# Attention and feed-forward on eight cores: projection in rows with a mean column, batch 0 taken to its feed-forward first, and every engine's order rewritten

## The chip, the cores and the metric

The kernel runs on all 8 cores of one Trainium2 chip (two dies of four cores). The input has 16 batches; each core works on two of them, called batch 0 and batch 1 below, and reads all the weights. No core talks to another. The metric is the device time of the slowest core, in microseconds (us).

## What is computed

```python
def xattn(q, k, v, Wc, bc):      # 16 heads of 16, in 4 groups of 4 heads that share k and v (64 wide)
    scores = jnp.einsum('bghsd,bgtd->bghst', qh, kh) * scale
    probs = jax.nn.softmax(scores, axis=-1)
    out = jnp.einsum('bghst,bgtd->bghsd', probs, vh)
    return out @ Wc.T + bc       # Wc is 256 x 256

def ffn(xt, ...):                # 128 experts, top 4, mixed from 8 bases of 128
    probs = jax.nn.softmax(xt @ w_router, axis=-1)
    topk_p, topk_idx = jax.lax.top_k(probs, 4)
    topk_w = topk_p / (jnp.sum(topk_p, axis=-1, keepdims=True) + 1e-8)
    basis = jax.nn.silu(gate) * up          # gate = xt @ w_gate, up = xt @ w_up: 256 x 1024 each
    mix = p / (jnp.sum(p, axis=-1, keepdims=True) + 1e-8)   # p from the amplitudes
    # out: every chosen expert mixes the bases, goes through w_down, weighted by topk_w * expert_scale
    shared = jax.nn.silu(xt @ shared_w_gate) * (xt @ shared_w_up) @ shared_w_down
    return out + shared

x = x + xattn(layernorm(x), ctx, ctx, Wc, bc)     # x: 16 x 128 x 256, ctx: 16 x 128 x 64
x = x + ffn(layernorm(x), ...)
```

## The kernel before

A batch is 128 rows (one per partition) by 256 columns. The program is written engine by engine: each engine has its own list of operations in a fixed order, and waits on semaphores where it needs another's result. An engine takes nothing out of order, so whatever stands behind a waiting operation waits too. Names of operations below are the small functions of the kernel, with (batch, half) behind them.

**Precision.** Products that must be exact to float32 are made from splits: a tensor is rounded (`_hi`) and the rest of it kept (`_lo`), and three products hi*hi, hi*lo, lo*hi are added. `wide` (L864) is such a triple, over one 128-row half c of the contraction, for 512 output columns. Each batch has four wide products `gate` and `up` (halves 0 and 1), and `shared_in`, each for c = 0 and 1; batch 1's last `up` is made as two quarters of 256 columns. The weights are split on the chip: `weight_hi` on POOL (L364, pieces 0 and 1) or ACT (L576, pieces 2, 3, 4), `weight_lo` on POOL (L370, one c at a time) or, for piece 4, on DVE (L1085). The pieces are 0: gate half 0, 1: up half 0, 2: gate half 1, 3: up half 1, 4: the shared weights.

**Start.** PE first runs 18 bf16 matmuls on constants (`keep_warm`, L694). It then makes the mean of the projection's rows (`mean_projection`, L701), from which ACT, POOL and PE make a centred and transposed projection `wcT_c` (`evacuate_wbar` L480, `center_projection` L352, `transpose_projection` L709, `evacuate_wcT` L486). DVE takes the statistics of x, POOL the inverse root (L334), and q is laid out in 64-wide blocks of parts (`q_hi`, `q_lo`, `q_again`).

**Attention.** Per batch and half: PE transposes q (`transpose_q`, L730) and k (L718), makes the scores once to get each row's maximum (`max_scores`, L743), DVE reduces them (`maxima`, L1093), PE transposes q again with the maximum in it (`transpose_q_max`, L757), makes the scores (L772), ACT takes the exponentials (L532), PE multiplies with the values (L791), ACT and PE bring them to rows (L543, L799), DVE divides (L1098, L1103), PE and ACT transpose again (L805, L547).

**Projection and second norm.** `seed_y` (L815) puts the centred x with bias, transposed, into a bank, and `project` (L822) adds the projected attention, transposed. `y_hi` (ACT, L551) and `y_lo` (DVE, L1126) split it; `transpose_x1` (L832, L833) brings the two parts back to rows, from which come the variance (DVE L1133, L1137, L1141; POOL `rsqrt2`, L413) and the residual (`residual`, ACT L571). The row's mean comes from DVE (`weigh_attn` L1113, `mean_of_residual` L1120).

**Feed-forward.** `route` (L844) makes the logits, `copy_logits` scales them by `rstd2` (L590), DVE finds the best (`best_logits`, `negate_top`, `mark_four`), ACT takes their exponentials (L595), DVE and PE turn them into eight coefficients (`choose`, `transpose_chosen`, `mix_experts`, `weigh`). ACT takes the tanh of the gates, scaled by `rstd2` (L606, L612), DVE multiplies (`gate` L1191, `basis` L1205). POOL adds the bases up (`sum_to_four`, ... ); for batch 1 it adds the first six (`add_45`, `add_most`) and PE adds `most` and the last two (L924, L928). `down_shared` (L940) and `down_mixed` (L945) make the output, DVE adds the residual (`output`, L1225), SyncE stores it.

**What sets the order.** On SP all loads are issued in the order x batch 0, context, projection, x batch 1, bias, pieces 0, 1, 2, 3, router, piece 4, the rest. On PE the wide products of batch 0 begin when its y is there and stand between the remaining operations of batch 1's attention.

## Time and profile before

| | us |
|---|---|
| median of 3 runs | 52.93 (52.89 to 53.55) |
| the profiled execution | 52.83 |
| its span, slowest core (core 5) | 50.6 |
| spans of the eight cores | 48.9 to 50.6 |
| busy on the page's core: PE | 43.1 (85%) |
| DVE | 32.3 (64%) |
| POOL | 31.6 (62%) |
| ACT | 28.9 (57%) |
| loads and stores, moved in all | 4.19 MB |

The span runs from a core's first instruction to its last; the 2.2 us beside it, up to 52.83, are outside every core's program. Times are given from the span's start. Busy time of PE is counted from an instruction's start to its modelled end, and neighbouring matmuls overlap, so the pace of PE is read from the distance between starts or from the chain's pieces, not from one instruction's duration. One float32 matmul of the program is two records in the trace; a float32 transpose or a product of rounded operands is one.

### The profile page before, as it was taken

How to read it: one execution, taken by the hardware profiler on the slowest of the kernel's cores; microseconds unless marked ns; L12 is line 12 of the kernel's file. 1: busy time of each engine (PE TensorE's matmuls, PEld its weight loads, DVE VectorE, ACT ScalarE, POOL GpSimd, SP SyncE). 2: the span in 40 equal slices, each digit the busy share in tenths (PEclk: the TensorE clock that was granted, in tenths of full speed). 3: DMA queues.
4: the chain of work that ended last, by engine and by line, in shares of the span. 5: the costliest groups of instructions: out<-in, count | busy, mean ns of one | idle time of the engine just before them, and what ended most of it. 6: DMA issues, size and time to landing. Idle time of an engine off the chain costs nothing.

```text
span 50.5 us, 992 instructions; the slowest of 8 cores (48.9 to 50.6 us)
## 1 busy us (share of the span) xinstructions
PE 43.1 (85%) x281; PEld 34.3 (68%) x281; DVE 32.3 (64%) x124; ACT 28.9 (57%) x68; POOL 31.6 (62%) x43
## 2 busy tenths in 40 slices
PE   3997199986997999179999999999999999899800
PEld 3773188955874959077588896898868888699500
DVE  2986540699899294500868975790999995963020
ACT  4802803497795989999989667393226503760200
POOL 3204700953799999999992999996000599886000
PEclk9999999999999999999999999999999999999999
DMA  0436589979997992000000000000000000000302
GB/s 0 130 88 178 144 177 185 105 144 230 387 372 197 356 317 77 0 0 0 6 0 0 0 0 0 0 0 13 0 0 0 0 0 0 0 0 0 104 13 91
DMA packets 3876, 4.19 MB, mean 83 GB/s; under 512 B 800, under 2 KB 2848, under 8 KB 3872
## 3 DMA queue, kind: packets, MB, share of 16 engines
q1 hardware_dynamic: 3872, 4.14, 30.8%
q8 instruction: 2, 0.03, 0.2%
q14 instruction: 2, 0.02, 0.1%
HBM read 3.88 MB, written 0.26 MB: 82 GB/s over the span
## 4 chain that ended last, share of the span: by engine, by line
PE 74%; DVE 8%; issue 7%; ACT 5%; ACTq 0%
PE bank L864 26%; PE bank L694 8%; PE bank L791 4%; PE bank L701 4%; PE bank L772 4%; PE bank L822 4%; PE bank L743 3%; PE bank L730 3%; PE bank L940 3%; PE bank L844 2%; DVE q_parts L1093 2%; PE bank L945 2%; PE bank L832 1%; DVE qT L1080 1%; PE bank L799 1%
## 5 line engine op out<-in xcount | busy, mean ns | idle before, releaser
L370 POOL TENSOR_TENSOR w_lo<-w_all,w_hi 128x512 fp32r<-128x512 f32 x8 | 11.4, 1439 | 0.2
L864 PE MATMUL bank<-w_hi,yT_hi 128*128 128x512 f32 (+1 forms) x22 | 9.1, 414 | 0.0
L864 PE MATMUL bank<-w_lo,yT_hi 128*128 128x512 f32 (+1 forms) x22 | 8.2, 374 | 0.0
L864 PE MATMUL bank<-w_hi,yT_lo 128*128 128x512 f32 (+1 forms) x22 | 8.2, 374 | 0.0
L1093 DVE TENSOR_REDUCE q_parts<-bank 128x4 fp32r<-128x512 f32 x8 | 5.3, 683 | 1.1 <-PE bank L743 1.1
L1205 DVE SCALAR_TENSOR_TENSOR bases<-bank,coeff,gated 128x128 f32<-128x128 f32 x16 | 4.7, 341 | 0.6 <-PE bank L864 0.5
L864 PEld LDWEIGHTS bank<-w_hi,yT_lo 128*128 128x128 f32 x22 | 4.1, 188 | 0.8
L694 PE MATMUL bank<-const-bfloat16-1.0 128*128 128x256 bf16 x18 | 4.0, 418 | 0.8 <-PEq L1374 0.8
L772 PE MATMUL bank<-q_maxT,kT 128*128 128x256 f32 x16 | 3.4, 312 | 1.4 <-ACT q_maxT L521 1.4
L864 PEld LDWEIGHTS bank<-w_hi,yT_hi 128*128 128x128 f32 x22 | 4.2, 191 | 0.5
L864 PEld LDWEIGHTS bank<-w_lo,yT_hi 128*128 128x128 f32 x22 | 4.2, 189 | 0.5
L418 POOL TENSOR_TENSOR sum<-bases 128x512 f32<-128x512 f32 x1 | 1.3, 1299 | 4.9 <-DVE bases L1205 4.9
L532 ACT ACTIVATE probs<-bank 128x512 f32<-128x512 f32 x7 | 4.1, 599 | 0.2
L772 PEld LDWEIGHTS bank<-q_maxT,kT 128*128 128x128 f32 x16 | 2.3, 190 | 2.4 <-ACT q_maxT L521 2.0
L606 ACT ACTIVATE tanh_g<-bank,rstd 128x512 f32<-128x512 f32 x4 | 2.8, 688 | 1.9 <-PE bank L864 1.8
L364 POOL TENSOR_TENSOR w_hi<-w_all,const-float32-1.0 128x1024 fp32r<-128x1024 f32 x2 | 3.8, 1898 | 0.0
L694 PEld LDWEIGHTS bank<-const-bfloat16-1.0 128*128 128x128 bf16 x18 | 2.6, 147 | 1.7 <-issue 0.7
L743 PE MATMUL bank<-kT,qT 128*128 128x256 f32 x16 | 3.6, 313 | 0.0
L701 PE MATMUL bank<-wc_sb,average 128*128 128x256 f32 x4 | 2.0, 667 | 1.4 <-issue 1.4
L576 ACT ACTIVATE w_hi<-w_all 128x1024 fp32r<-128x1024 f32 x3 | 3.1, 1050 | 0.0
L352 POOL TENSOR_TENSOR wc_c<-wc_sb,wbar 128x256 f32<-128x256 f32 x2 | 1.4, 735 | 2.4 <-ACT wbar L480 2.4
L334 POOL TENSOR_TENSOR rstd<-var_eps,neg_half 128x1 f32<-128x1 f32 x2 | 1.2, 582 | 2.7 <-DVE var_eps L1050 2.7
(147 smaller groups left out, 112.6 us busy)
## 6 DMA issues: line engine op xcount, KB each, us to landing
w_all<-in_L_ffn_w_gate SPq DMA_DIRECT2D x2, 512.0 KB, 9.3
w_all<-in_L_ffn_w_up SPq DMA_DIRECT2D x2, 512.0 KB, 10.9
rows<-in_x SPq DMA_DIRECT2D x2, 128.0 KB, 3.4
wc_sb<-in_L_xattn_Wc SPq DMA_DIRECT2D x1, 256.0 KB, 4.4
w_all<-in_L_ffn_shared_w_gate SPq DMA_DIRECT2D x1, 256.0 KB, 9.6
w_all<-in_L_ffn_shared_w_up SPq DMA_DIRECT2D x1, 256.0 KB, 9.6
down_sb<-in_L_ffn_shared_w_down SPq DMA_DIRECT2D x1, 256.0 KB, 7.7
out<-out_sb SPq DMA_DIRECT2D x2, 128.0 KB, 1.7
```

The source lines that it names most:

```text
L364: nc.gpsimd.tensor_tensor(piece(w_hi, i), piece(w_all, i), nc.const_aps.tensor(1.0, [P, KC, W], F32), ALU.mult).then_inc(w_hi_done[i], 1)
L370: nc.gpsimd.tensor_tensor(piece(w_lo, i)[:, c, :], piece(w_all, i)[:, c, :], f32(piece(w_hi, i)[:, c, :]), ALU.subtract).then_inc(w_lo_don ...
L532: nc.scalar.activation(probs[n][v][:, :, :].rearrange("t x s -> t (x s)"), ps_score[v % 2][:, :], ACT.Exp, scale=SCORE_SCALE).then_inc(pro ...
L576: nc.scalar.activation(piece(w_hi, i), piece(w_all, i), ACT.Copy).then_inc(w_hi_done[i], 1)
L606: nc.scalar.activation(tanh_g[half][n][:, :], ffn_bank(n, "gate", half)[:, :], ACT.Tanh, scale=rstd2[n][:, 1:2]).then_inc(tanh_done[n], 1)
L694: nc.tensor.matmul(dst[:, 0:W // 2], ones[:, 0:P], ones[:, 0:W // 2], start=True, stop=True)
L701: t = nc.tensor.matmul(ps_w[:, 0:D], average[:, :], wc_sb[:, m, :], start=(m == 0), stop=(m == KC - 1))
L743: t = nc.tensor.matmul(ps_max[p][:, 2 * T * j:2 * T * (j + 1)], qT[n][:, h, 2 * p + j, :], kT[:, n, p, :, :].rearrange("r a t -> r (a t)") ...
L772: t = nc.tensor.matmul(ps_score[p][:, 2 * S * a:2 * S * (a + 1)], kT[:, n, p, a, :], q_maxT[n][:, h, 2 * p:2 * p + 2, :].rearrange("r j s ...
L864: t = nc.tensor.matmul(ffn_bank(n, what, half)[:, 0:width], l[n][:, c, :], r[:, c, col:col + width], start=(c == 0 and i == 0), stop=(c == ...
L1093: nc.vector.tensor_reduce(places[:, p, :, :, 3 * DH], ps_max[p][:, :].rearrange("s (j a t) -> s j a t", a=2, t=T), AX.X, ALU.max).then_inc ...
L1205: nc.vector.scalar_tensor_tensor(out=bases[n][:, k, :], in0=src, scalar=coeff[n][:, k:k + 1], in1=gated[half][n][:, i * I:(i + 1) * I], op ...
```

## The change

**Projection.** The mean of the projection's rows is no longer made ahead. The projection is transposed as loaded; DVE sums each row of the transposed matrix (`sum_projection`), turns the sum into minus the mean (`negate_projection_mean`), which is stored as a 257th column of `wcT_c` and added as a bias by ACT when it copies the matrix out (two copies of 256 columns). `project` now gives rows, not a transposed result: one matmul of 257 columns per half, of which the last is minus the mean of the attention's part. DVE adds the centred x with bias (`add_projection`) and makes the row's mean (`mean_of_residual`); `transpose_y`, two float32 transposes, stands in place of the four matmuls of `transpose_x1`. `seed_y`, `weigh_attn`, `residual`, `evacuate_wbar`, `center_projection` and `center_bias` go; the bias is loaded as one row, spread to all partitions by one PE matmul (`broadcast_bias`), and `add_bias` moves from POOL to DVE. The statistics are taken from y in SBUF.

**Norm and routing.** `copy_logits` no longer scales, so no longer waits for `rstd2`; the scale is in `negate_top` and `exp_logits`, which wait for it now. `route` waits for `y_hi` and `y_lo` instead of the residual. `variance2` is three small operations instead of one. `output` adds the mean.

**Attention's layout.** The q blocks are ordered so that a half h holds two groups whole, and pairs p are of heads within it; the operations are as many and as wide. The two half-width first evacuations of `q_maxT` and first exponentials become whole ones. For batch 1 `q_lo` is one subtraction from a normalised copy that ACT makes (`normalize_second`).

**Splits.** POOL rounds pieces 0 and 2, ACT 4, 1 and 3. The lower part of piece 4 moves from DVE (one operation of 1024 columns) to POOL (two of 512).

**Sum of bases.** POOL adds only batch 1's first four; PE adds that sum and bases 4 to 7 (five float32 matmuls in place of three).

**Orders.** All five lists are rewritten; the banks of shared, mixed and output results move with them.

```diff
+            load_weights(0, w_gate, 0)
+            load_weights(2, w_gate, 1)
             sp.dma_start(router_sb[:, :, :], w_router.rearrange("(c p) n -> p c n", p=P)).then_inc(router_loaded, 16)
+            load_weights(1, w_up, 0)
+            load_weights(3, w_up, 1)
...
+                act.wait_ge(wc_mean_done, KC)
+                for c in range(KC):
+                    nc.scalar.activation(wcT_c[:, c, 0:D], ps_w[:, c * D:(c + 1) * D], ACT.Identity,
+                                         bias=wcT_c[:, c, D:D + 1]).then_inc(wcT_done, 1)
...
                 act.wait_ge(route_ps, n + 1)
-                act.wait_ge(rstd2_done, n + 1)
-                nc.scalar.activation(logits[n][:, 0:E], ps_route[n][:, LOG:LOG + E], ACT.Copy,
-                                     scale=rstd2[n][:, 0:1]).then_inc(logits_done, 1)
+                nc.scalar.activation(logits[n][:, 0:E], ps_route[n][:, LOG:LOG + E], ACT.Copy).then_inc(logits_done, 1)
 
             def exp_logits(n):
                 act.wait_ge(neg_top_done, n + 1)
                 nc.scalar.activation(ps_route[n][:, EXP:EXP + E], logits[n][:, 0:E], ACT.Exp, bias=neg_top[n][:, 0:1],
-                                     accum_out=exp_sum[n][:, 0:1]).then_inc(exp_done, 1)
+                                     scale=rstd2[n][:, 0:1], accum_out=exp_sum[n][:, 0:1]).then_inc(exp_done, 1)
...
+            def broadcast_bias():
+
+                pe.wait_ge(bias_loaded, 16)
+                nc.tensor.matmul(ps_w[:, 0:D], nc.const_aps.tensor(1.0, [1, P], F32), bias_row[:, :], start=True, stop=True
+                                 ).then_inc(bias_ps, 1)
+
+            def transpose_projection():
                 pe.wait_ge(wc_loaded, 16)
-                pe.wait_ge(consts_made, CONSTS)
-                for m in range(KC):
-                    t = nc.tensor.matmul(ps_w[:, 0:D], average[:, :], wc_sb[:, m, :], start=(m == 0), stop=(m == KC - 1))
-                t.then_inc(wbar_ps, 1)
-
-            def transpose_projection():
-                pe.wait_ge(wc_c_done, KC)
-                pe.wait_ge(wbar_done, 1)
+                pe.wait_ge(bias_mean_done, 1)
+                pe.wait_ge(xcb_done, 2)
                 for c in range(KC):
                     for m in range(KC):
                         t = nc.tensor.transpose(ps_w[:, c * D + m * P:c * D + (m + 1) * P],
-                                                wc_c[:, m, c * P:(c + 1) * P], ident_f[:, :])
+                                                wc_sb[:, m, c * P:(c + 1) * P], ident_f[:, :])
...
             def project(n, p):
+
                 pe.wait_ge(attnT_done[n], p + 1)
-                pe.wait_ge(wcT_done, 1)
-                for c in range(KC):
-                    t = nc.tensor.matmul(ps_y[n][:, c * S:(c + 1) * S], wcT_c[:, p, c * P:(c + 1) * P], attnT[n][:, p, :],
-                                         start=False, stop=(p == 1 and c == KC - 1), skip_group_check=True)
+                pe.wait_ge(wcT_done, KC)
+                if p == 0:
+                    if n == 0:
+                        pe.wait_ge(qT_done[1][1], 2)
+                    else:
+                        pe.wait_ge(q_max_done[1], 4)
+                t = nc.tensor.matmul(ps_y[n][:, 0:D + 1], attnT[n][:, p, :], wcT_c[:, p, :], start=(p == 0), stop=(p == 1))
                 if p == 1:
                     t.then_inc(y_ps, 1)
 
-            def transpose_x1(n):
-                pe.wait_ge(y_hi_done, n + 1)
-                pe.wait_ge(y_lo_done, n + 1)
+            def transpose_y(n):
+                pe.wait_ge(y_done, n + 1)
+                pe.wait_ge(x1_mean_done, n + 1)
                 for c in range(KC):
-                    at = ps_x1[n][:, c * P:(c + 1) * P]
-                    nc.tensor.matmul(at, yT_hi[n][:, c, :], ident_r[:, :], start=(c == 0), stop=False, skip_group_check=True)
-                    t = nc.tensor.matmul(at, yT_lo[n][:, c, :], ident_r[:, :], start=False, stop=(c == KC - 1),
-                                         skip_group_check=True)
-                t.then_inc(x1_ps, 1)
+                    t = nc.tensor.transpose(ps_y[n][:, c * S:(c + 1) * S], y[n][:, c * P:(c + 1) * P], ident_f[:, :])
+                t.then_inc(yT_ps, 1)
...
-                pe.wait_ge(x1_done, n + 1)
-                pe.wait_ge(stats2_done, n + 1)
+                pe.wait_ge(y_hi_done, n + 1)
+                pe.wait_ge(y_lo_done, n + 1)
...
-                    if i == 2:
-                        pe.wait_ge(y_lo_done, n + 1)
...
+            def add_first_half():
+
+                pe.wait_ge(z_done, 2)
                 pe.wait_ge(zT_done, 1)
-                nc.tensor.matmul(ps_z[1][:, 0:S], most[:, :], ident_f[:, :], start=True, stop=False)
+                nc.tensor.matmul(ps_z[:, S:2 * S], zsum[1][:, :], ident_f[:, :], start=True, stop=False)
...
+            def add_bias(n):
+
+                dve.wait_ge(bias_mean_done, 1)
+                dve.wait_ge(centered, n + 1)
+                nc.vector.scalar_tensor_tensor(out=xcb[n][:, :], in0=ps_w[:, 0:D], scalar=bias_mean[:, 0:1], in1=xc[n][:, :],
+                                               op0=ALU.subtract, op1=ALU.add).then_inc(xcb_done, 1)
+
+            def sum_projection():
+
+                dve.wait_ge(wcT_ps, 1)
+                nc.vector.tensor_reduce(wc_sum[:, :], ps_w[:, :].rearrange("p (c n) -> p c n", c=KC), AX.X, ALU.add
+                                        ).then_inc(wc_sum_done, 1)
+
+            def negate_projection_mean():
+                dve.wait_ge(wc_sum_done, 1)
+                for c in range(KC):
+                    nc.vector.tensor_scalar(wcT_c[:, c, D:D + 1], wc_sum[:, c:c + 1], -1.0 / D, None, ALU.mult).then_inc(wc_mean_done, 1)
...
-                dve.wait_ge(attn_mean_done, n + 1)
-                dve.wait_ge(bias_mean_done, 1)
-                nc.vector.tensor_scalar(x1_mean[n][:, :], attn_mean[n][:, :], moments[n][:, 0:1], bias_mean[:, 0:1],
-                                        ALU.add, ALU.add).then_inc(x1_mean_done, 1)
+
+                dve.wait_ge(y_ps, n + 1)
+                dve.wait_ge(mean_in_done, n + 1)
+                nc.vector.tensor_scalar(x1_mean[n][:, :], ps_y[n][:, D:D + 1], -1.0, mean_in[n][:, 0:1], ALU.mult, ALU.add
+                                        ).then_inc(x1_mean_done, 1)
+
+            def add_projection(n):
+                dve.wait_ge(y_ps, n + 1)
+                dve.wait_ge(xcb_done, 2)
+                nc.vector.tensor_tensor(y[n][:, :], ps_y[n][:, 0:D], xcb[n][:, :], ALU.add).then_inc(y_done, 1)
...
+                dve.wait_ge(rstd2_done, n + 1)
+                nc.vector.tensor_scalar(neg_top[n][:, :], top8[n][:, 0:1], rstd2[n][:, 0:1], -1.0, ALU.mult, ALU.mult
+                                        ).then_inc(neg_top_done, 1)
...
+                nc.vector.scalar_tensor_tensor(out=out_sb[n][:, :], in0=ps_out[n][:, 0:D], scalar=x1_mean[n][:, 0:1],
+                                               in1=y[n][:, :], op0=ALU.add, op1=ALU.add).then_inc(out_done, 1)
```

The start of PE's list, from the constant matmuls to the first transposes of q with its maximum. Before:

```order
L694 MATMUL bank<-const-bfloat16-1.0 128x256 x18
L701 MATMUL bank<-wc_sb,average 128x256 x2
L718 MATMUL bank<-ident_r,k_parts 128x128 x4
L730 MATMUL bank<-ident_r,q_parts 128x128 x8
L718 MATMUL bank<-ident_r,k_parts 128x128 x4
L743 MATMUL bank<-kT,qT 128x256 x4
L709 MATMUL bank<-ident_f,wc_c 128x128 x4
L757 MATMUL bank<-ident_r,q_parts 128x128 x4
```

and in the changed kernel, where L655 is the transposes of k, L667 those of q, L680 `max_scores`, L637 `broadcast_bias` and L694 `transpose_q_max`:

```order
L632 MATMUL bank<-const-bfloat16-1.0 128x256 x18
L655 MATMUL bank<-ident_r,k_parts 128x128 x4
L667 MATMUL bank<-ident_r,q_parts 128x128 x4
L655 MATMUL bank<-ident_r,k_parts 128x128 x4
L680 MATMUL bank<-kT,qT 128x256 x2
L667 MATMUL bank<-ident_r,q_parts 128x128 x4
L680 MATMUL bank<-kT,qT 128x256 x2
L637 MATMUL bank<-bias_row,const-float32-1.0 128x256
L680 MATMUL bank<-kT,qT 128x256 x2
L694 MATMUL bank<-ident_r,q_parts 128x128 x4
```

The mean's two matmuls are gone from between the constant matmuls and the first transposes; the second half of q is transposed after batch 1's k and the first maxima scores, and the projection's transposes stand behind the first scores (not shown).

The middle of POOL's list, from the first rounding of weights to the first `rsqrt2` (L413). Before:

```order
L364 TENSOR_TENSOR w_hi<-w_all,const-float32-1.0 128x2x512 [waits w_loaded0]
L370 TENSOR_TENSOR w_lo<-w_all,w_hi 128x512 [waits w_hi_done0]
L364 TENSOR_TENSOR w_hi<-w_all,const-float32-1.0 128x2x512 [waits w_loaded1]
L370 TENSOR_TENSOR w_lo<-w_all,w_hi 128x512 [waits w_hi_done1]
L387 TENSOR_TENSOR router_lo<-router_sb,router_hi 128x256 [waits router_hi_done,router_loaded]
L370 TENSOR_TENSOR w_lo<-w_all,w_hi 128x512 [waits w_hi_done2]
L370 TENSOR_TENSOR w_lo<-w_all,w_hi 128x512 [waits w_hi_done0]
L370 TENSOR_TENSOR w_lo<-w_all,w_hi 128x512 [waits w_hi_done1]
L413 TENSOR_TENSOR rstd<-var,neg_half 128x2 [waits var2_done]
```

and now, where L346 is `weight_hi`, L352 `weight_lo`, L358 the router's lower part and L375 `rsqrt2`:

```order
L346 TENSOR_TENSOR w_hi<-w_all,const-float32-1.0 128x2x512 [waits w_loaded0]
L346 TENSOR_TENSOR w_hi<-w_all,const-float32-1.0 128x2x512 [waits w_loaded2]
L336 COPY v_ones<-ctx_sb 128x4x16 [waits ctx_loaded,consts_made]
L352 TENSOR_TENSOR w_lo<-w_all,w_hi 128x512 [waits w_hi_done2]
L352 TENSOR_TENSOR w_lo<-w_all,w_hi 128x512 [waits w_hi_done0] x2
L358 TENSOR_TENSOR router_lo<-router_sb,router_hi 128x256 [waits router_hi_done,router_loaded]
L352 TENSOR_TENSOR w_lo<-w_all,w_hi 128x512 [waits w_hi_done2]
L352 TENSOR_TENSOR w_lo<-w_all,w_hi 128x512 [waits w_hi_done4] x2
L352 TENSOR_TENSOR w_lo<-w_all,w_hi 128x512 [waits w_hi_done1]
L375 TENSOR_TENSOR rstd<-var,neg_half 128x2 [waits var2_done]
```

Seven lower parts stand ahead of the first `rsqrt2` instead of five, two of them of piece 4, which ACT rounds late.

ACT's list around the first operations that wait for `rstd2`. Before:

```order
L547 ACTIVATE attnT<-bank 128x128 [waits attnT_ps1] x2
L590 ACTIVATE logits<-bank,rstd 128x128 [waits rstd2_done,route_ps]
L580 ACTIVATE down_hi<-down_sb 128x512 [waits down_loaded]
L595 ACTIVATE bank,exp_sum<-logits,neg_top 128x128 [waits neg_top_done]
L551 ACTIVATE yT_hi<-bank 128x256 [waits y_ps]
L606 ACTIVATE tanh_g<-bank,rstd 128x512 [waits rstd2_done,gate_ps0]
```

and now, where L532 is `copy_logits`, L519 `weight_hi`, L553 `tanh_shared`, L500 `y_hi` of batch 1, L547 `tanh` and L536 `exp_logits`:

```order
L496 ACTIVATE attnT<-bank 128x128 [waits attnT_ps1] x2
L523 ACTIVATE down_hi<-down_sb 128x512 [waits down_loaded]
L532 ACTIVATE logits<-bank 128x128 [waits route_ps]
L519 ACTIVATE w_hi<-w_all 128x2x512 [waits w_loaded3]
L553 ACTIVATE tanh_s<-bank,rstd 128x256 [waits rstd2_done,shared_ps]
L500 ACTIVATE yT_hi<-bank 128x256 [waits yT_ps]
L547 ACTIVATE tanh_g<-bank,rstd 128x512 [waits rstd2_done,gate_ps1_0]
L532 ACTIVATE logits<-bank 128x128 [waits route_ps]
L536 ACTIVATE bank,exp_sum<-logits,neg_top,rstd 128x128 [waits neg_top_done]
```

The first operation behind a wait for `rstd2` is now `tanh_shared`, and `y_hi` of batch 1 stands behind it, as it stood behind `copy_logits` and `exp_logits` before.

## Rows read from the trace of the kernel before

**Rows 1.** Answer on the cores: span and mean granted clock of two of eight.
```profile
core 5: 50.6 us, clock 0.994
core 7: 49.4 us, clock 0.998
```
**Rows 2.** The chain that ended last, core 5, its start: start us, us, what.
```profile
4.78 1.21 issue
5.98 2.04 PE bank L701 x4
...
9.04 0.42 DVE qT L1080
```
**Rows 3.** Timeline of PE, core 5: start us, us, engine, line, operation, tiles, shapes.
```profile
7.47 1.03 PE L718 MATMUL bank<-ident_r,k_parts 128*128 128x128 f32 x4
8.29 1.07 PE L730 MATMUL bank<-ident_r,q_parts 128*128 128x128 f32 x8
9.20 0.50 PE L718 MATMUL bank<-ident_r,k_parts 128*128 128x128 f32 x4
```
**Rows 4.** Timeline of PE, core 7, the mean of the projection.
```profile
6.04 1.10 PE L701 MATMUL bank<-wc_sb,average 128*128 128x256 f32 x4 [1.27 <-issue]
```
**Rows 5.** Busy time by stretch: stretch, length, PE, PEld, DVE, ACT, POOL, clock, DMA.
```profile
24.50:42.30 17.80, 17.80 (x99) 14.50 (x97) 14.20 (x60) 9.41 (x23) 11.74 (x12) 1.00 0.00 1
42.30:47.70 5.40, 5.20 (x39) 4.46 (x37) 2.47 (x8) 2.52 (x7) 3.39 (x6) 1.00 0.07 24
```
**Rows 6.** The same chain, core 5, pieces of its second half.
```profile
29.61 1.40 PE bank L864 x6
...
46.06 0.45 PE bank L928 x4
46.51 0.71 PE bank L940 x6
47.22 0.45 PE bank L945 x2
...
47.69 0.42 DVE out_sb L1225
```
**Rows 7.** Timeline of DVE, core 5.
```profile
4.99 0.32 DVE L1074 TENSOR_TENSOR q_parts<-normed,q_parts 128x128 fp32r<-128x128 f32 x1
...
10.16 1.27 DVE L1093 TENSOR_REDUCE q_parts<-bank 128x4 fp32r<-128x512 f32 x2
...
18.15 0.69 DVE L1093 TENSOR_REDUCE q_parts<-bank 128x4 fp32r<-128x512 f32 x1
...
24.08 0.42 DVE L1126 TENSOR_TENSOR yT_lo<-bank,yT_hi 128x256 fp32r<-128x256 f32 x1
```
**Rows 8.** Timeline of ACT, core 5.
```profile
16.91 1.09 ACT L532 ACTIVATE probs<-bank 128x512 f32<-128x512 f32 x2
...
24.27 1.05 ACT L576 ACTIVATE w_hi<-w_all 128x1024 fp32r<-128x1024 f32 x1
```
**Rows 9.** Timeline of POOL, core 5.
```profile
15.09 1.89 POOL L364 TENSOR_TENSOR w_hi<-w_all,const-float32-1.0 128x1024 fp32r<-128x1024 f32 x1
...
20.27 1.55 POOL L370 TENSOR_TENSOR w_lo<-w_all,w_hi 128x512 fp32r<-128x512 f32 x1
...
22.47 3.76 POOL L370 TENSOR_TENSOR w_lo<-w_all,w_hi 128x512 fp32r<-128x512 f32 x3
...
28.03 4.74 POOL L370 TENSOR_TENSOR w_lo<-w_all,w_hi 128x512 fp32r<-128x512 f32 x3
...
33.97 0.70 POOL L413 TENSOR_TENSOR rstd<-var,neg_half 128x2 f32<-128x2 f32 x1
```
**Rows 10.** Timeline of DVE, core 5, the split of piece 4.
```profile
27.92 1.22 DVE L1085 TENSOR_TENSOR w_lo<-w_all,w_hi 128x1024 fp32r<-128x1024 f32 x1
```
**Rows 11.** DMA issues around 3.1 us (first gate piece): tile, queue, size, us to landing.
```profile
w_all<-in_L_ffn_w_gate SPq DMA_DIRECT2D x1, 512.0 KB, 7.8
```

500 lines of the change are left out of this document (207 added, 293 removed).

## Prediction

> **What bounds the kernel now.** I read the answer on the cores first: core 5 is the slowest at 50.6 us, core 7 takes 49.4 [rows 1]. Then the chain of core 5: after the constant matmuls PE waits 1.21 us for the projection's load, takes 2.04 us for its mean, and only then come the transposes that DVE's first copy of q waits for, at 9.04 [rows 2]. The q parts themselves were ready at 4.99 + 0.32 = 5.31 [rows 7]. So some 3 us of the start are a queue in front of attention, not attention. Next the stretches: from 24.5 to 42.3 PE has no gap (17.80 of 17.80), and 5.20 of 5.40 in the tail [rows 5]. From the split of batch 0's y (24.08 + 0.42 = 24.50 [rows 7]) to the last matmul (47.67 [rows 6]) are 23.2 us, PE busy 23.0. The end is therefore set by when the feed-forward starts, and by how much PE has in it. Between the two lies attention, a chain of PE, DVE and ACT: eight maxima of some 0.64 us each (1.27 for two), from 10.16 to 18.84 [rows 7].
>
> **Which clock.** On core 5 the four transposes of k start at 7.47 and the next at 8.29, 0.205 each; the four at 9.20 take 0.50 with their end, against 1.03 [rows 3]. The mean takes 2.04 us there and 1.10 on core 7 [rows 2, 4]. Core 5 thus ran at 1.2 GHz until about 8.6 and then at 2.4, while the granted clock shows 0.994 [rows 1]; core 7 was at 2.4 from 6.04. I work out core 5.
>
> **Stage 1, to the first copy of q.** The mean is gone, and the transposes need only k and q parts. They start at 4.85, when the constant matmuls end (4.78 [rows 2]). I keep 1.2 GHz until 8.6: four of k to 5.67, four of q to 6.5 at 0.205, end of the last 0.2 later, DVE starts at 6.73 instead of 9.04: 2.31 earlier.
>
> **Stage 2, to the last maxima.** At 1.2 GHz follow k of batch 1 (to 7.3) and the first scores (to 7.75); the first maxima run 8.05 to 8.7 instead of starting at 10.16. The second need q's second half (to 8.6) and end at 9.75. Batch 1's q_lo now waits for ACT's normalised copy, which stands behind three evacuations of 0.5 (1.09 for two [rows 8]): ready 10.2, done 10.8. Added on DVE here: two add_bias of 0.35 (as the 0.42 of y_lo [rows 7], less its end), behind the bias matmul and ACT's mean, done at 11.55. PE reaches the projection's transposes, which wait for them, at 11.75, so they cost PE nothing; if DVE were later, scores and the next maxima would wait behind. Maxima 3 and 4 then run 11.5 to 12.85. The projection's row sums (one 512-wide reduction, 0.64) and two tiny operations end at 13.8, and the last four maxima end at 16.4 instead of 18.84: 2.44 earlier. So the added 1.6 us of DVE work eat what x's earlier load and the removed half-width pieces give.
>
> **Stage 3, to batch 0's y.** Walked with ACT at 0.50 for 512 columns (0.6 until ready), 0.33 for 256, 0.20 for 128: values of the first half 13.7 to 14.4, last exponentials of batch 0 at 16.03, divisions at 16.85 and 18.25, project done 19.7, add_projection and mean 20.2, transposes 20.65, y_hi 21.3, y_lo 21.75. That is 2.75 before today's 24.50. The piece of ACT that rounds weights here today (1.05 [rows 8]) moves behind y_hi, which helps; DVE's add and the second wait chain (add, transpose, round, subtract in place of round, subtract) cost 0.9 of it.
>
> **Stage 4, PE from there on.** 18 triples at 0.70 and four of 256 columns at 0.35 (six matmuls 1.40 [rows 6]): 14.0. Route, transposes and the like, 25 records of 128 columns at 0.113 (four 0.45): 2.8. Sum of bases, five float32 matmuls, ten records: 1.13, which is 0.45 more than today. Two projections of 257 columns and two down_mixed, 0.45 each: 1.8. down_shared twice 0.71: 1.4. Coefficients 0.3. Together 21.45. The transposes of x1 and one of values have left the stretch. I add 0.2 of waits and 0.2 for the end of the last. 21.8 + 21.85 = 43.6 against 47.67.
>
> **What has to be ready.** POOL's list: the first gate piece lands at 3.1 + 7.8 = 10.9 [rows 11], rounded in 1.89; piece 2 lands about 13.5 as the second piece does today, rounded by 15.4; then lower parts of 1.25 each (3.76 for three [rows 9]) and the router 0.73: router ready 20.2 (needed 21.8). Lower part of piece 4 must wait until ACT has rounded it, 1.05 behind y_hi, at 22.4; then 23.7 and 24.95 (needed 24.8 and 25.95), piece 1 at 26.2, rsqrt2 0.7 [rows 9] at 26.9, piece 3 at 28.2, down_lo 29.45, piece 1's second 30.7, rsqrt2 31.4, piece 3's second 32.7. PE wants that last one at 33.0: slack 0.3. Behind rsqrt2 stand, on ACT, tanh_shared, y_hi of batch 1 and then tanh; on DVE negate_top and y_lo of batch 1; PE's second route waits for these. I get y_lo at 28.6 against 29.0. The tail: last gate 38.65, tanh 39.4, gated 40.1, bases 41.3, while PE is busy with quarters and down_shared until 40.8 and the adds to 41.9. PE stays the bound.
>
> **The port.** While DVE subtracts piece 4 (27.92 to 29.14 [rows 10]) POOL's three lower parts take 4.74 instead of 3.76 [rows 9]: the collision costs POOL 0.98. Moving it to POOL costs 2.5 and returns that, so 1.5 net, already in the walk of POOL's list.
>
> **What no row shows.** The bias matmul has a one-row operand: between one record of 128 columns (0.11) and a float32 matmul of 256 (0.45 [rows 6]); I take 0.43, its width being that one's. The row sums: between a maxima (0.64) and nothing, as they could hide in a wait for the next scores; I take 0.64, the shape being the same. Three one-column operations for the variance instead of one: 0.07 to 0.3 each; they stand on the way to rsqrt2, whose queue is full until 26.2 anyway, so nothing for batch 0; for batch 1 rsqrt2 is free at 30.7 and the variance is there at 30.2. Without that cover they would cost up to 0.6. q's new layout and the copies with a bias: as the operations they replace, 0 to 0.1 each over ten on the path, so up to 1.0, which is in the range and not in the sum. The projection's 257 columns in place of 256: nothing, or at most a second pass, 0.45 twice.
>
> **The sum.** 2.75 at the start and in attention, 1.3 in PE's stretch: 4.07, all of it off the profiled 52.83: 48.8. The profiled run lies 0.1 below the median 52.93, which is inside the spread.
>
> **Rivals.** (a) *The clock stays low.* Without the mean PE does little but transposes and short scores with waits between from 4.85 on. If 1.2 GHz lasts to 12 instead of 8.6, the PE operations there (twelve transposes at 0.085, eight 256-wide matmuls at 0.12, the bias and the projection's transposes at 0.45 each, about 2.9 us at 2.4 GHz) take twice that; some lie beside ACT and DVE, so between a third and all of the 2.9 shows, and I take 1.9: 50.7. Against it: core 5 rose at 8.6 having run since 5.98 after a gap of 1.21 [rows 2], and in the new order PE runs from 4.85 to 8.6 with no gap of that length. The Trainium skill, page TensorE: Matmul & The Clock Gate, Part 4, says transposes don't count as PE being busy; by that rule this is what happens here, and the time would be this rival's; rows 3 can't tell, as the rise came among transposes but behind 2 us of plain matmuls. Chance 0.17. (b) *POOL's list binds.* If nine lower parts each take 1.55, as one does today beside DVE [rows 9], instead of 1.28, the last is 2.4 later, less 0.3 slack: 50.9. DVE is busier beside POOL than before, but mostly reads PSUM. Chance 0.10. (c) *Slower than before.* One mechanism: rsqrt2 of batch 0 stands behind seven lower parts, and y of batch 1 behind it. Its slack is 0.4; past that PE's second route and all behind it move one for one. At 2.25 each, which is 1.28 plus the 0.98 of the collision, seven are 6.8 late: 55.2. It decides from a mean of 1.9 per part (4.07 + 0.4 late over seven). No row has more than one such collision. Chance 0.05. (d) *Half the gain is lost in small waits*, as (a) and (b) together: within 2% of before, 51.9 to 54.0. Chance 0.08.
>
> **Numbers.** The forecast as worked out has 0.60. Faster by over 2% (below 51.87; about what a measurement of this kernel can tell) takes the forecast, (a), (b): 0.60 + 0.17 + 0.10 = 0.87; the same is (d), 0.08; slower is (c), 0.05. The range goes from 48.0 (a core at 2.4 GHz from the start gets its first q copy 0.7 earlier, and some waits vanish) to 51.2, past (a) and (b).
>
> **What would show it.** Right: first q copy of DVE near 6.7 on a slow-starting core, the last maxima near 16.4, first wide product near 22.4, PE without a gap from there to 43.6. Wrong: transposes at 0.205 after 8.6 (a); PE waiting for w_lo at the second up half 1 of batch 0, or for router_lo (b); ACT idle for rsqrt2 beyond 27 (c); PE idle in attention for anything DVE does late (stage 2, the projection's sums).

## The result and the profile after

The changed kernel takes **52.67 us** (median of 22 runs, 51.44 to 53.02) against 53.55 us for the kernel before (22 runs, 52.89 to 54.03) on the same chip: ratio 0.973, 95% interval 0.968 to 0.979. By the ratio it is 2.7% faster, by the two medians 1.6%, where 7.6% were predicted: the ratios here leave out executions in which one die lay behind the other at a lower clock or that were over 1.5% above the fastest, which leaves 3 of these 22 (51.44, 52.08 and 52.16 us), while medians and their ranges keep all. The profiled execution took 52.61 us.

The answer on the cores, to be held against [rows 1]:

```profile
core 0: 48.9 us, clock 0.964
core 1: 50.8 us, clock 0.999
core 2: 49.6 us, clock 0.931
core 3: 47.2 us, clock 1.000
core 4: 50.5 us, clock 0.998
core 5: 47.3 us, clock 0.964
core 6: 50.5 us, clock 0.932
core 7: 50.6 us, clock 0.998
```

Cores 3 and 5 are 2 us under the 49.4 us of [rows 1], and four others stand where its core 5 stood, at 50.5 to 50.8. The metric is the slowest of the eight, so the gain reached some cores and hardly the time. Core 3, the best, and core 1, the worst, run the same program. The timeline of PE on core 3, its start (to be held against [rows 3]; in brackets the idle time before and what ended it):

```profile
5.46 0.50 PE L655 MATMUL bank<-ident_r,k_parts 128*128 128x128 f32 x4 [0.69 <-POOL k_parts L330]
6.20 0.50 PE L667 MATMUL bank<-ident_r,q_parts 128*128 128x128 f32 x4 [0.23 <-DVE q_parts L998]
8.31 0.69 PE L637 MATMUL bank<-bias_row,const-float32-1.0 1*128 1x256 f32 x2
12.37 0.54 PE L694 MATMUL bank<-ident_r,q_parts 128*128 128x128 f32 x4
```

The same on core 1:

```profile
5.79 0.72 PE L655 MATMUL bank<-ident_r,k_parts 128*128 128x128 f32 x4 [1.02 <-POOL k_parts L330]
9.57 1.22 PE L637 MATMUL bank<-bias_row,const-float32-1.0 1*128 1x256 f32 x2
13.19 0.72 PE L667 MATMUL bank<-ident_r,q_parts 128*128 128x128 f32 x4
14.26 1.05 PE L646 MATMUL bank<-ident_f,wc_sb 128*128 128x128 f32 x4
```

Four transposes take 0.50 us on core 3 and 0.72 on core 1, the bias matmul 0.69 and 1.22: core 3 is at 2.4 GHz, core 1 at 1.2, and stays there until about 16.6 us. In [rows 3] the kernel before had risen by 9.20 us.

The timelines of DVE and of POOL show the second difference, core 3 first:

```profile
9.78 0.54 DVE L998 TENSOR_TENSOR q_parts<-normed,q_parts 128x128 fp32r<-128x128 f32 x2 [0.28 <-ACT normed L467]
...
10.82 3.75 POOL L346 TENSOR_TENSOR w_hi<-w_all,const-float32-1.0 128x1024 fp32r<-128x1024 f32 x2 [0.84 <-DMA w_all<-in_L_ffn_w_gate]
```

and core 1:

```profile
10.79 2.29 DVE L998 TENSOR_TENSOR q_parts<-normed,q_parts 128x128 fp32r<-128x128 f32 x2 [0.23 <-ACT normed L467]
...
11.00 3.84 POOL L346 TENSOR_TENSOR w_hi<-w_all,const-float32-1.0 128x1024 fp32r<-128x1024 f32 x2
```

DVE's two lower parts of batch 1's queries take 0.54 us where POOL's rounding of the gate weights starts after them (there POOL still waits 0.84 us for the load), and 2.29 where it starts 0.21 us into them. One POOL piece is 1.9 us: the second of DVE's pair ends when POOL's first piece does (13.08 against 12.9 us), while the first, begun before it, is through. All eight cores, read from the same views; *pair* is L998 as above, *first transposes* the start of L655, *at 1.2 GHz* the stretch in which four transposes take 0.67 to 0.72 us or, where the clock fell after a rise, in which the granted clock is 0.5:

| core | first transposes | at 1.2 GHz | pair | router starts | last product ends | span |
|---|---|---|---|---|---|---|
| 3 | 5.46 | never | 0.54 | 21.93 | 44.40 | 47.2 |
| 5 | 4.80 | 8.5 to 11.9 | 0.54 | 22.04 | 44.53 | 47.3 |
| 0 | 4.76 | 11.2 to 14.6 | 2.23 | 23.61 | 46.15 | 48.9 |
| 2 | 5.56 | 7.7 to 14.5 | 2.30 | 24.28 | 46.82 | 49.6 |
| 6 | 4.83 | to about 6.5, 10.1 to 16.9 | 2.24 | 24.77 | 47.38 | 50.5 |
| 4 | 5.69 | 5.7 to 16.6 | 2.29 | 25.23 | 47.73 | 50.5 |
| 7 | 5.73 | 5.7 to 16.6 | 2.29 | 25.25 | 47.77 | 50.6 |
| 1 | 5.79 | 5.8 to 16.6 | 2.29 | 25.48 | 48.01 | 50.8 |

The whole spread lies ahead of the router: from there to the last product every core takes 22.47 to 22.61 us. The start alone does not make it: from the first transposes to the router core 3 takes 16.5 us, core 5 17.2, core 0 18.9 and core 1 19.7. In the chain that ended last on core 1 the start reads (start us, us, what):

```profile
1.18 3.28 DMA ctx_sb<-in_ctx
...
4.60 0.24 POOL v_ones L336
4.84 0.53 POOL rstd L326
...
6.52 0.72 PE bank L667 x4
```

Against [rows 2] the wait for the projection's load and the mean are gone, and a wait for the context has taken their place: the new order puts POOL's copy of the values, which needs the context, ahead of the scale of x's rows.

### The profile page after: what moved, and what is told of

Same layout as the page of the kernel before. It is cut to its first block, busy times and chain, and to the rows that moved or that the text cites. A ratio compares the mean times of both kernels' runs of the same rounds, so it can differ in the third digit from the quotient of the medians.

```text
span 50.8 us, 960 instructions; the slowest of 8 cores (47.2 to 50.8 us)
## 1 busy us (share of the span) xinstructions
PE 45.0 (89%) x267; PEld 35.0 (69%) x267; DVE 33.7 (66%) x122; ACT 28.1 (55%) x66; POOL 28.4 (56%) x38
## 3 DMA queue, kind: packets, MB, share of 16 engines
q1 hardware_dynamic: 3730, 4.01, 26.9%
## 4 chain that ended last, share of the span: by engine, by line
PE 63%; DVE 12%; ACT 6%; DMA 6%; issue 4%; POOL 2%; SPq 1%; ACTq 0%; POOLq 0%
PE bank L789 23%; PE bank L680 7%; DMA ctx_sb<-in_ctx 6%; PE bank L667 5%; ACT probs L487 4%; PE bank L709 3%; PE bank L870 3%; DVE q_parts L1029 3%; PE bank L694 2%; PE bank L728 2%; PE bank L637 2%; PE bank L858 2%; PE bank L753 2%; PE bank L875 2%; PE bank L771 2%
## 5 line engine op out<-in xcount | busy, mean ns | idle before, releaser
L352 POOL TENSOR_TENSOR w_lo<-w_all,w_hi 128x512 fp32r<-128x512 f32 x10 | 12.7, 1286 | 4.4 <-ACT w_hi L519 4.4
L487 ACT ACTIVATE probs<-bank 128x512 f32<-128x512 f32 x8 | 4.7, 599 | 1.2 <-PE bank L709 1.1
L680 PE MATMUL bank<-kT,qT 128*128 128x256 f32 x16 | 4.8, 407 | 0.1
L709 PE MATMUL bank<-q_maxT,kT 128*128 128x256 f32 x16 | 4.1, 354 | 0.0
L680 PEld LDWEIGHTS bank<-kT,qT 128*128 128x128 f32 x16 | 3.4, 272 | 0.9 <-issue 0.9
L547 ACT ACTIVATE tanh_g<-bank,rstd 128x512 f32<-128x512 f32 x4 | 2.7, 686 | 2.1 <-PE bank L789 2.1
L346 POOL TENSOR_TENSOR w_hi<-w_all,const-float32-1.0 128x1024 fp32r<-128x1024 f32 x2 | 3.8, 1938 | 0.0
L476 ACT ACTIVATE qT<-bank 128x512 fp32r<-128x512 f32 x3 | 1.8, 598 | 2.9 <-PE bank L667 2.9
L709 PEld LDWEIGHTS bank<-q_maxT,kT 128*128 128x128 f32 x16 | 2.8, 222 | 0.8 <-issue 0.6
L519 ACT ACTIVATE w_hi<-w_all 128x1024 fp32r<-128x1024 f32 x3 | 3.2, 1069 | 0.0
L481 ACT ACTIVATE q_maxT<-bank 128x512 fp32r<-128x512 f32 x4 | 2.4, 596 | 1.2 <-PE bank L694 1.2
L998 DVE TENSOR_TENSOR q_parts<-normed,q_parts 128x128 fp32r<-128x128 f32 x4 | 2.9, 739 | 0.2 <-ACT normed L467 0.2
```

Source lines behind the costliest of these rows:

```text
L346: nc.gpsimd.tensor_tensor(piece(w_hi, i), piece(w_all, i), nc.const_aps.tensor(1.0, [P, KC, W], F32), ALU.mult).then_inc(w_hi_done[i], 1)
L352: nc.gpsimd.tensor_tensor(piece(w_lo, i)[:, c, :], piece(w_all, i)[:, c, :], f32(piece(w_hi, i)[:, c, :]), ALU.subtract).then_inc(w_lo_don ...
L487: nc.scalar.activation(probs[n][v][:, :, :].rearrange("t x s -> t (x s)"), ps_score[v % 2][:, :], ACT.Exp, scale=SCORE_SCALE).then_inc(pro ...
L519: nc.scalar.activation(piece(w_hi, i), piece(w_all, i), ACT.Copy).then_inc(w_hi_done[i], 1)
L547: nc.scalar.activation(tanh_g[half][n][:, :], ffn_bank(n, "gate", half)[:, :], ACT.Tanh, scale=rstd2[n][:, 1:2]).then_inc(tanh_done[half][ ...
L680: t = nc.tensor.matmul(ps_max[p][:, 2 * T * j:2 * T * (j + 1)], qT[n][:, h, 2 * p + j, :], kT[:, n, h, :, :].rearrange("r a t -> r (a t)") ...
```

## The experiments

Theory A: TensorE's clock. The mean of the projection was the steady work that brought PE to 2.4 GHz; without it the first stretch runs at 1.2. Theory B, in the first runs, is its rival: waits of the new order make the loss, not the clock. Theory C came up on the way: the collision of DVE's pair with POOL's `w_hi`. Theory D, in the last runs: the clock at the start and the collision are each enough to make a core slow. The runs were made on several chips; the kernel before, timed beside each group of them, had medians of 53.43 to 53.61 us. What is a filler below is `keep_warm`, the bf16 constant matmuls, into a bank that is free. Unless said otherwise each kernel computes what the reference does.

### The clock: fillers, a start of plain matmuls, and the mean moved in the kernel before

**e1.** Two fillers behind each of PE's first twelve steps:

```diff
             transpose_k(0)
+            keep_warm(2, bank[5])
             transpose_q(0, 0)
+            keep_warm(2, bank[5])
...
```

> The changed kernel with two bf16 matmuls on constants (256 columns, results never read) behind each of the first twelve PE steps, from the first transposes of k to the last transposes of q: 24 more. Theory A, the clock: cores that stay at 1.2 GHz to some 16.6 us do so because PE does only short transposes and scores there; with plain matmuls between, all cores rise before 10 us, their spans go from 50-51 to 47-48 and the time to about 50 (2.5 us less than the changed kernel). Theory B, a new wait of the order (the context's load ahead of the first inverse root, DVE's added work) sets the loss, not the clock: the fillers add their own 24 x 0.107 = 2.6 us where PE is the bound, so 52.7 to 55, and the first route stays at 24 us or later on the slowest core.

52.50 us (4 runs, 51.50 to 52.68), just under theory B's 52.7 to 55, and on the slowest core the router starts at 25.57 us, late as B had it. Six cores were at 2.4 GHz throughout, with spans of 47.5 to 49.7 (the 49.7 is core 1, with the pair at 2.21 us); cores 3 and 7 started at 1.2 GHz (to about 9.2 and 9.8 us) and also had the pair at 2.2 us: 50.7 and 50.9. The slow stretches after 10 us went; the time did not.

**e2.** Two float32 matmuls on x at the start:

```diff
             keep_warm(18, bank[3])
             pe.wait_ge(const_made, 1)
+            pe.wait_ge(x_loaded[0], 16)
+            for _ in range(2):
+                nc.tensor.matmul(bank[5][:, 0:D], ident_f[:, :], rows[:, 0, :], start=True, stop=True)
```

> The changed kernel with two float32 matmuls of 256 columns (four records, as many and as wide as the removed mean of the projection, on x in place of the projection, results never read) between the constant matmuls and the first transposes. Theory A, the clock: these matmuls were what raised the clock by 8.6 us in the kernel before, so the slow stretches to 16.6 go; price 1.1 to 2.0 us at the start, gain some 3 us on the slow cores: 51.3 to 52. Theory B: the clock does not hang on them; the time rises by 0.5 to 1.5 us to 53.2 to 54, and cores still run at 1.2 GHz after 12 us.

52.75 us (10 runs), ratio 0.989 (0.981 to 0.996). All eight cores were at 2.4 GHz from 6.7 us on, as theory A says; the time that either expected (51.3 to 52, or 53.2 to 54) did not come. Five then fell back at 12 to 14 us, all five with the pair at 2.2 us (49.7 to 50.6); of the three with 0.54 one fell at 10.8 (48.7) and two never did (46.6, 47.8).

**e4.** In the kernel before, the mean behind the transposes of q and k, nothing else:

```diff
-            mean_projection()
             transpose_k(0)
...
+            mean_projection()
```

> The kernel before with one edit: the mean of the projection stands behind the transposes of q and k instead of ahead of them, as the changed kernel has no such matmuls ahead. Theory A, the clock: more cores stay at 1.2 GHz past 9 us; the 2 us that the queue lost its head give less than 1 us on the slowest core: 52.8 to 53.8 (ratio 0.99 to 1.01). Theory B, the mean was only a queue: the first copies of q come 1.1 to 2 us earlier and the time falls by 1 or more, to 52.4 or less, since batch 1's q and the centred projection have slack.

56.74 us (4 runs: 53.70, 56.69, 56.79, 57.02) against 53.43. The profiled execution is the fastest, 0.3 us above the kernel before. In it cores 1, 2 and 5 were at 1.2 GHz from 5.5 us through the whole mean (2.04 us, to 9.6 to 9.8) and at 2.4 by 10.5, and reached the router at 27.9 to 28.2 us, the others at 25.8 to 26.5. On these three the rise came behind the mean, as it did in [rows 3]; on core 4 it came at about 6.5, ahead of the mean. In the three other executions single cores took 52.7 to 54.8 us, at mean granted clocks of 0.935 to 0.968. They have no trace, so what cost them 3 us more is not shown. Theory B, by which the mean was only a queue (52.4 us or less), is out by every execution.

### The start: POOL's copy, and a longer warm-up

**e3.** POOL's copy of the values behind the keys:

```diff
-            copy_values(0)
             rsqrt(0)
             k_lo(0)
             k_lo(1)
+            copy_values(0)
```

> The changed kernel with POOL's copy of the values of batch 0, which waits for the context's load, behind the first inverse root and the k parts instead of ahead of them. Theory A, the clock: where the context lands at 4.4 the first inverse root comes 0.8 us earlier and q is ready 0.8 earlier, but cores at 1.2 GHz have PE as their bound from 5.7 on; k still needs the context, so at most 0.3 us is gained: 52.3 to 52.7. Theory B, the new wait is the loss: 0.8 to 1 us is gained: 51.7 to 51.9.

52.13 us (6 runs, 51.39 to 55.32), about 0.5 less than the changed kernel, and between the times of the two theories. The first transposes start at 4.7 to 5.6 us instead of up to 5.79; slow stretches stay on seven cores.

**e5.** `keep_warm(24, bank[3])` in place of 18.

> The changed kernel with 24 instead of 18 warm-up matmuls ahead of the first transposes, nothing else; six more at the 0.107 us that they take there end near 5.5 us, about when the first input of the attention of batch 0 is there. Theory A (the clock is lost in the sparse stretch of the new order, wherever TensorE waits in it): more cores start at 2.4 GHz (four transposes at 0.50 us at 5 to 7 us), but the later waits of the new order are untouched, so cores still fall to 1.2 GHz somewhere between 7 and 17 us; the slowest core stays at 50 to 51 us, the time at 51.8 to 52.7 us. Theory B (the only loss is the gap of 0.9 to 1.5 us between the warm-up and the first transposes): all cores stay at 2.4 GHz to the router, which starts at 22 to 23 us, and the time is 49.5 to 50.5 us.

52.87 us (11 runs, 52.37 to 53.22), ratio 0.995 (0.988 to 1.001): nothing gained, far from theory B and 0.2 above theory A's upper end. But the spans fall into two sets. Cores 0, 5 and 7 had the pair at 0.54 us, never fell, and took 47.7, 47.7 and 46.6 us; the other five had it at 2.24, and took 49.7 to 50.6. PE on core 1 of this run:

```profile
10.25 0.47 PE L680 MATMUL bank<-kT,qT 128*128 128x256 f32 x2
11.81 0.72 PE L667 MATMUL bank<-ident_r,q_parts 128*128 128x128 f32 x4 [1.09 <-issue]
12.33 0.76 PE L709 MATMUL bank<-q_maxT,kT 128*128 128x256 f32 x2
```

The pair starts at 9.46 us and takes 2.25, to 11.71. PE stands still for 1.09 us until then (the view names no releaser, the times do), and comes back at 1.2 GHz (0.72 for four transposes). On the four other cores the same wait is 1.09 to 1.10 us, and PE is at 1.2 GHz at once or within 1.5 us; on the three without it, it never is. The collision costs its wait and the clock behind it: from the first transposes to the router the five take 18.7 to 20.2 us, the three 16.3 to 16.5.

**e6.** e5 and the fillers of e1 together.

> The run before this one with two filler matmuls (128 x 128 columns of bf16, result unused, in a bank that is free) behind each of the first twelve steps of TensorE, 24 in all. The fillers alone kept six of eight cores at 2.4 GHz, and the two others were at 1.2 GHz to 9 us, from their start. Theory A: with the start covered too, no core shows a stretch at 1.2 GHz of over 2 us; the slowest core has its router at 24.3 us or earlier and a span of 49.7 us or less, the time is 50.5 to 51.5 us. Rival: the slow start is not from the gap but from each core's late inputs; then two cores still start at 1.2 GHz, and the time stays at 52.5 us.

52.09 us (4 runs, 51.81 to 52.47), ratio 0.975 (0.963 to 0.987). As theory A said, no core has a stretch at 1.2 GHz of over 2 us. But the router of the slowest is at 24.77, not 24.3, and the time 0.6 above the expectation. The five cores with the pair at 2.2 us take 48.9 to 50.5, the three others 48.4 to 48.7. With the clock held, the collision remains, and 24 fillers cost time of their own: where the pair is short, first transposes to router takes 17.4 us, against 16.3 to 16.5 in e5.

**e7.** 24 warm-up matmuls, the copy of e3, and 16 fillers only ahead of steps that wait.

> Three edits to the changed kernel: 24 warm-up matmuls, GpSimd's copy of the first value half behind its work for the first lower part of the keys (so that the scale of the first rows no longer waits for the context load), and 16 fillers placed only ahead of the steps where TensorE was seen to wait. Theory A (clock and the late context load make all of the lost time of the first half): cores start at 4.7 to 5.5 us, stay at 2.4 GHz, reach the router at 22 to 23 us and end at 47.2 to 48.5 us; the time is 49 to 50.3 us. Rival (something else spreads the cores): the slowest core stays at 50 us or more, the time at 52 us.

51.14 us (4 runs, 51.09 to 51.30), ratio 0.957 (0.952 to 0.963). This misses its expectation of 49 to 50.3 too, and shows by how much: cores 0, 2, 4 and 7 with the pair at 0.54 take 47.8 to 48.5, cores 1, 3, 5 and 6 with 2.25 take 48.7 to 49.4. Core 0 and core 5 start alike (5.92 and 5.95 us) and reach the router at 22.74 and 24.07, both at 2.4 GHz: the collision by itself is worth 1.3 us. That comparison is what led to theory C.

Over the eight traced executions without the hold of e9 (the changed kernel, e1 to e3, e5 to e8), 39 cores had the pair at 2.21 to 2.30 us, with spans of 48.7 to 50.9, and 25 had it at 0.51 to 0.59, with 45.9 to 49.0.

### The second half: mixing earlier

**e8.** DVE's five small operations for the amplitudes ahead of `reciprocal(1, 1)`:

```diff
             divide(1, 0)
+            add_powers()
...
+            mix_powers()
             reciprocal(1, 1)
...
-            mix_powers()
             variance2(1)
```

> The changed kernel with VectorE's five small operations that mix the amplitudes placed ahead of its reciprocal of batch 1 instead of behind it, away from GpSimd's lower parts of w that made the last of them 0.78 to 0.87 us instead of 0.28. If the 0.65 us that the second half lost against the forecast sits there, then the mixing takes 0.3 us, TensorE's idle 0.38 us ahead of the transposes of chosen is gone, and router to last product takes 22.0 us instead of 22.45 to 22.55; the time goes down by 0.3 to 0.5 us, to 52.2 us, which the scatter of the clock's fall will partly hide. If the idle time is set by another thing (the softmax of the router, or the share itself), the second half stays at 22.45 or more, wherever the mixing stands.

The timeline of DVE in the changed kernel, core 3:

```profile
29.42 0.48 DVE L1160 SCALAR_TENSOR_TENSOR shared<-bank,half_rvar,gated_s 128x256 f32<-128x256 f32 x1
29.82 0.87 DVE L1189 TENSOR_SCALAR mix<-power,power_rec,escale 128x8 f32<-128x8 f32 x1
```

and of PE there:

```profile
31.73 0.33 PE L778 MATMUL bank<-ident_f,chosen 128*128 128x128 f32 x1 [0.38 <-DVE chosen L1110]
```

In e8 `mix` takes 0.52 to 0.53 us, and PE on core 3 goes on without the idle time:

```profile
30.61 0.40 PE L789 MATMUL bank<-w_hi,yT_lo 128*128 128x512 f32 x1
30.85 0.28 PE L778 MATMUL bank<-ident_f,chosen 128*128 128x128 f32 x1
```

From router to last product core 3 takes 21.96 us (21.56 to 43.52) instead of 22.47 (21.93 to 44.40). The gain is there, at 0.5 us for an expected 0.45 to 0.55. `mix` itself took 0.52, not the expected 0.3: at 22.87 it still runs beside lower parts of POOL (22.08 to 25.86). So the earlier place is what helped; how much of the lost 0.5 was the collision is not separated. The time did not show it: 52.62 us (4 runs), as the slowest core is set in the first half.

### The collision taken away

**e9.** One wait on POOL:

```diff
             q_again(1)
+            pool.wait_ge(q_lo_done[1], 4)
             weight_hi(0)
```

> The changed kernel with one added wait: GpSimd starts its two upper parts of w only when VectorE's lower parts of the queries of batch 1 are done. In every traced run of the changed kernel and its variants so far, a core where the first upper part starts before that pair of VectorE ends shows the pair at 2.2 to 2.3 us in place of 0.54 us, and these cores have spans of 48.9 to 51 us; where the weights land later, the pair takes 0.54 us and the spans are 45.9 to 47.7 us (one at 49.4). Theory C (the two engines exclude each other on that pair, and this is the larger part of the missing gain): the pair takes 0.54 us on all eight cores, the spread shrinks, the slowest core has the router at 23.5 to 24 us and a span of about 49.2 us, and the time goes down by about 1.7 us, to 50.9 us (50.3 to 51.5). Theory A (TensorE's clock alone): the cores that start at 1.2 GHz stay there to 16 us, the slowest span stays at 50.5 to 51 us and the time at 52.2 us or more. GpSimd's start is put off by at most 0.7 us, and it waited 2.0 to 4.4 us for ScalarE later, so it loses nothing.

The pair takes 0.54 to 0.60 us on all eight cores, and the time is 52.61 us (6 runs, 52.23 to 52.78), against 50.9 expected by theory C: no gain. Neither theory was whole. The cores again, with their first transposes:

```profile
core 0: 46.6 us, clock 1.000
core 1: 50.3 us, clock 0.932
core 2: 46.7 us, clock 1.000
core 3: 50.5 us, clock 0.995
core 4: 49.7 us, clock 0.931
core 5: 49.8 us, clock 0.931
core 6: 49.5 us, clock 0.931
core 7: 46.6 us, clock 1.000
```

Core 0, then core 3 with its pair, then core 1:

```profile
4.84 0.50 PE L656 MATMUL bank<-ident_r,k_parts 128*128 128x128 f32 x4 [0.32 <-POOL k_parts L330]
```

```profile
6.25 0.72 PE L656 MATMUL bank<-ident_r,k_parts 128*128 128x128 f32 x4 [1.47 <-POOL k_parts L330]
...
11.25 0.60 DVE L999 TENSOR_TENSOR q_parts<-normed,q_parts 128x128 fp32r<-128x128 f32 x2 [0.23 <-ACT normed L468]
```

```profile
6.45 0.51 PE L656 MATMUL bank<-ident_r,k_parts 128*128 128x128 f32 x4 [1.68 <-POOL k_parts L330]
```

Where the context is there in time (cores 0, 2, 7), PE waits at most 0.34 us, runs at 2.4 GHz throughout and ends at 43.8 to 43.9 us. The five others stood still for 1.19 to 1.68 us. Core 3 starts at 1.2 GHz and stays there to about 15.6; cores 1, 4, 5 and 6 start at 2.4, fall between 7.2 and 8.5 us and come back between 14.0 and 15.2. Put the runs side by side, by core, with the span and, in brackets, the time from the first transposes to the router:

| | pair at 0.54 to 0.60 us | pair at 2.24 to 2.29 us |
|---|---|---|
| at 2.4 GHz from 6.3 to 10 us | 46.6 to 47.7 (16.3 to 16.5) (e9, e5) | 49.7 to 50.6 (18.7 to 20.2) (e5) |
| at 1.2 GHz before 9 us | 49.5 to 50.5 (18.2 to 19.0) (e9) | 50.5 to 50.8 (19.5 to 19.7) (changed kernel, cores 1, 4, 7) |

Either cause alone puts a core's span back by 2 to 4 us, and both together hardly more. In e9 0.9 to 1.6 us of that is the later start itself (first transposes at 5.75 to 6.45 us against 4.84 to 4.91), and 1.7 to 2.5 the stretch behind it. On core 1 of the changed kernel PE, at half its pace, works on scores until 13.04 and starts the transposes that wait for the pair at 13.19; on core 1 of e5, at full pace, it stood still for 1.09. With eight cores, some of which always have one or the other, taking away one cause leaves the time as it was. The two do not explain every fall: core 5 of the changed kernel had neither the wait nor the long pair, and was at 1.2 GHz from 8.5 to 11.9 us (17.2 us from first transposes to router). Why the clock falls there is open.

**e12.** Both causes: the wait of e9 and the 24 warm-up matmuls of e5.

> The changed kernel with two edits only: the held upper parts and 24 warm-up matmuls; no early mixing, no later value copy, no filler. Theory D (two causes that each set the slowest of eight cores alone: cores that start at 1.2 GHz stay there to 13 to 17 us, and cores in which VectorE's pair is held up for 1.7 us leave TensorE waiting, after which its clock falls; so taking away either one changes nothing, and both together bring the gain): nearly all cores look like cores 0, 5 and 7 of the run with 24 warm-up matmuls alone, the slowest span is 47.8 us, the time 49.9 to 50.4 us. Theory A (the clock alone, falling in the sparse stretch whatever VectorE does) has some cores at 50 us and the time at 52.4 us.

51.85 us (4 runs: 50.42, 51.49, 52.22, 52.27). In the best one all cores are at 46.8 to 48.4. In each of the others seven are at 46.7 to 48.5 and a single one at 49.4, 50.3 or 50.2: in the profiled execution core 6, whose keys came latest (first transposes at 6.45 us), was at 1.2 GHz from 11.2 to 14.6. Core 2, at 6.42 and after a longer wait (1.33 us against 1.14), kept 2.4, so late keys alone do not decide it. Theory D's core level is what the run shows on all but one core; its time of 49.9 to 50.4 was all but met by one execution of four (50.42) and missed by three.

**e13.** The wait of e9 and the copy of e3, with 18 warm-up matmuls.

> The held upper parts and GpSimd's value copy behind the keys, with the 18 warm-up matmuls of the changed kernel. By theory D the start is still open to 1.2 GHz on cores whose keys are late: in the run with the later copy alone, the cores without the collision had spans of 49.0, 47.3 and 47.2 us, the 49.0 with a slow stretch from 7.4 to 13.5 us. So the slowest span is 49.0 to 49.5 us and the time 51.1 to 51.7 us, between this run's neighbours. If the 24 warm-up matmuls are not needed, the time is 50.3 us or less.

52.53 us (5 runs, 52.26 to 52.59), ratio 0.977 (0.971 to 0.983), 0.8 above the expectation: core 2, from its start at 1.2 GHz, has 50.3 with the pair short, and cores 0, 1 and 7 fell between 7 and 9 us (48.9 to 49.8). So the longer warm-up is needed, not only earlier keys.

**e10, e14.** Four edits: the wait of e9, the copy of e3, 24 warm-up matmuls, and the mixing of e8; no filler.

> The held upper parts, the early mixing of the amplitudes (0.6 us of the second half in its own run), GpSimd's value copy behind the keys, and 24 warm-up matmuls, without any filler. By theory C plus these: 49.5 to 50.5 us; some cores may still fall to 1.2 GHz where TensorE waits, and the slowest span is then 48.5 us. If the clock costs nothing by itself once the pair is short (its slow stretch lies only where TensorE would wait anyway), this is as fast as the next run; if it does cost, the next one is faster by 0.5 us or more.

> The kernel with the held upper parts, the early mixing, the later value copy and 24 warm-up matmuls once more, for an interval. By its earlier run 49.1 to 50.1 us, a ratio to the kernel before of 0.925 to 0.935. Against the run with the first two of the four edits missing it shows what the mixing (0.6 us) and the copy bring.

49.63 us (4 runs, 49.09 to 52.25), and again 49.44 us (6 runs, 49.24 to 50.33), ratio **0.921 (0.917 to 0.926)**: 7.9% faster than before. Even so two cores of the second one's profiled execution (50.33 us) were at 1.2 GHz from about 10.5 to 13.8 us and took 48.3. The profile of the first one:

```profile
core 3: us, PE busy (x) PEld busy (x) DVE busy (x) ACT busy (x) POOL busy (x), PEclk, DMA share, GB/s
4.90:22.10 17.20, 16.01 (x130) 11.48 (x129) 11.74 (x35) 14.26 (x35) 11.66 (x14) 1.00 0.70 193
22.10:44.10 22.00, 21.98 (x125) 18.30 (x125) 16.12 (x70) 11.40 (x28) 15.24 (x16) 1.00 0.00 1
```

against the same two stretches of the changed kernel, on its core 3:

```profile
4.90:21.90 17.00, 15.02 (x124) 10.66 (x125) 12.26 (x36) 14.38 (x35) 11.68 (x14) 1.00 0.71 196
21.90:44.40 22.50, 22.10 (x125) 18.25 (x125) 16.20 (x70) 11.41 (x28) 15.28 (x16) 1.00 0.00 1
```

The second half is now 22.00 us with PE busy for 21.98, as in [rows 5]; the first is what only the best core had before.

**e11.** The same with the 16 fillers of e7 (there four cores, not five as the expectation has it, had the pair at 0.54).

> The same with the 16 fillers of the earlier run that took 51.14 us, thus that run with the held upper parts and the early mixing. There, five of eight cores had the pair at 0.54 us and spans of 47.8 to 48.7 us, and the slowest, with 2.25 us, 49.4 us. Less 0.8 us for the pair on the slowest core, less 0.6 us for the mixing: slowest span 48.0 us, time 49.8 us (49.3 to 50.3). If the pair was not what made cores 1 and 5 late there, the time is 50.5 us.

49.73 us (6 runs, 49.34 to 52.59), ratio 0.927 (0.922 to 0.932): as expected, and not better than without fillers. Against e7, which lacks only the hold and the mixing, it is 1.4 us less; the mixing was worth 0.5 in e8, which leaves 0.9 for the hold.

## Why the prediction was off

- **What bounds the kernel**: held. The second half is PE's on every core (22.10 of 22.50 us on core 3).
- **Stage 1** failed in two terms, which are the first cause of the miss. "They start at 4.85, when the constant matmuls end": on five of eight cores they start at 5.46 to 5.79, because the context lands at 3.1 to 4.5 us and the keys are split only then; in the kernel before the mean stood in front and hid that. "I keep 1.2 GHz until 8.6": this is the step that cost most. I carried the moment of the rise over from a trace in which 2 us of plain matmuls stood ahead of it. In the changed kernel cores 1, 4 and 7 stay at 1.2 GHz to 16.6; with two such matmuls put back (e2) all eight are at 2.4 by 6.7. It is not a strict rule: core 6 of the changed kernel rose at about 6.5 without them. Core 3 has its first q copy at 6.74 us against my 6.73, which is luck: 6.73 was worked out for a core at 1.2 GHz that starts at 4.85, and core 3 is at 2.4 and starts 0.6 later. Core 0, at 2.4 GHz and in time, has it at 6.04, where the range put such a core. On core 1 it comes at 7.28, because q's lower parts are ready at 6.51 instead of 5.31, behind the scale of x's rows that waits for the context. The 0.205 us per transpose was too high: those of [rows 3] came behind float32 matmuls, and on core 1 four at 1.2 GHz take 0.52 from start to start (6.52 to 7.04), 0.13 each.
- **Stage 2** failed in one term. "Ready 10.2, done 10.8" for batch 1's lower parts: they start at 9.1 to 10.8, but on six cores end 1.7 us late. Both halves of this were on my page. I had the gate piece landing at 10.9 and POOL rounding it at once, and I had priced the port from [rows 9, 10]. I did not lay the one over the other: by my own times the two missed each other by 0.1 us. On the six cores the piece was there when POOL came to it, at 9.24 to 11.00. The wait that follows was put at nothing; it is 1.1 us on PE where the clock was at 2.4 (e5), and 1.3 us to the router with the clock held (e7). In the kernel before this piece was rounded only from 15.09 on [rows 9], behind POOL's own work on the bias, which the change moved to DVE. The last maxima end at 16.0 on core 3 (forecast 16.4), where neither cause struck.
- **Stage 3**, y_lo at 21.75: 21.78 on core 3 (21.36 + 0.42), but 25.32 on core 1 (24.90 + 0.42), which sets the time. These 3.5 us are most of the miss of 3.9 (52.67 against 48.8).
- **Stage 4**, 21.85 us: 22.47 to 22.61. The term "0.2 of waits" was too small; moving `mix` and the four operations before it took 0.5 of it away (e8).
- **POOL's list and rivals (b), (c)**: both rivals fell. The timeline of POOL, core 3, against [rows 9]:

```profile
22.45 3.78 POOL L352 TENSOR_TENSOR w_lo<-w_all,w_hi 128x512 fp32r<-128x512 f32 x3 [2.04 <-ACT w_hi L519]
26.22 0.70 POOL L375 TENSOR_TENSOR rstd<-var,neg_half 128x2 f32<-128x2 f32 x1
```

  The lower parts took 1.26 us each, not 1.55, rsqrt2 came 0.7 before my 26.9, and POOL had waited 2.04 us for ACT.
- **Rival (a)**, 50.7 us at a chance of 0.17, named a mechanism that did happen, and undersized it: 1.2 GHz lasted to 16.6 us on three cores, not to 12, and the time is 52.67. That time lies in the range of rival (d), which had "small waits" for it; those are not what the traces show. The rule of the Trainium skill's page TensorE: Matmul & The Clock Gate, Part 4, that stood beside it fits these three cores; core 3 kept 2.4 GHz through the same transposes, and core 6 rose among them, which it does not fit.
- **The sum** was made for one core. The metric takes the worst of eight, and the change made the start depend on loads whose landing differs by over 1 us from core to core. The best cores (46.5 us in single executions) have the forecast's span, 48.8 less the 2.2 us that lie around it, 46.6; but they are cores at 2.4 GHz, and the forecast was for one that starts at 1.2. With both causes away, and the later copy and the earlier mixing, the time is 49.44, 0.6 above the forecast; against the 53.61 of the kernel before beside it that is 4.17 less, where the forecast took 4.07 off 52.83.

## What to carry to other kernels

When a change removes steady matmul work from the start, price everything behind it at both clock levels, core by core, and look at what a core does whose input comes latest; if two causes each put some cores back to the old time, removing one shows nothing, so compare cores within a run, not only medians. When work is taken off GpSimd, ask what moves forward there and which VectorE instructions with two SBUF inputs it will now meet; one wait that orders the two cost nothing here (e9), as GpSimd waited 2.04 us for ScalarE later. Fillers on TensorE were worth 0.8 us while it had waits of 1 us (e6 against e5), and nothing once these were gone (e11 against e14 and e10).

## What was not expected of the hardware

- A subtraction of two SBUF tiles on VectorE (0.27 us) that meets GpSimd's 1.9 us operation waits for all of it: 2.21 to 2.30 us for the pair on 39 cores. The Trainium skill, page SBUF — State Buffer, section Who interferes with whom, says that a VectorE instruction with two SBUF inputs contends with a GpSimd instruction that reads SBUF, that the port pair the two share is an exclusive lock, and that the order of issue decides who blocks; the trace agrees, with 13.08 us for the end of the one and 12.9 for the other's first piece.
- An operation on 8 columns (`mix`) took 0.28 us in the kernel before with GpSimd idle (core 5, at 27.73), and beside GpSimd's lower parts 0.52 to 0.53 in e8 and 0.86 to 0.89 in the changed kernel.
- The granted clock can miss a core that was slow from the start: core 1 of the changed kernel, at 1.2 GHz by its transposes from 5.8 to 16.6 us, has 1.00 in that stretch, while core 2, which fell at 7.7, has 0.50 from 7.7 to 14 and a mean of 0.931. The duration of a known shape is the safer reading.
